# An attention kernel with its query halves side by side, and the products with ones fed by sums of probability tiles

## The chip, the cores and the metric

The kernel runs on one core of a Trainium2 chip. The metric is device time in microseconds (us) from launch to end, taken as the median over runs; 0.2% is about 6 us. The engines are TensorE (PE, and PEld for its weight loads), VectorE (DVE), ScalarE (ACT), GpSimd (POOL) and SyncE (SP), whose queue starts most DMAs. PSUM has eight banks here, each 128 x 512 float32. PE alone fills them, ACT and DVE read them.

## The reference, cut to what matters

Eight images of 256 channels and 32 x 32 = 1024 positions go through a normalisation and a first layer: attention with 8 heads of 32 channels over all 1024 positions, mixed with a fixed diffusion of the values. Then comes a second layer: an attention over a window of 7 positions, and a gated sum of 8 experts.

```python
qkv = einsum('bchw,oc->bohw', x, qkv_w) + qkv_b
attn = softmax(einsum('bnd,bmd->bnm', q, k) / sqrt(32))       # 64 matrices of 1024 x 1024
attn_out = einsum('bnm,bmd->bnd', attn, v)
out = alpha * attn_out + (1 - alpha) * (L_hat @ L_hat @ L_hat @ v)
x = x + (einsum('bchw,oc->bohw', out, proj_w) + proj_b)
# then, on tokens: t = t + window_attention(ln(t)); t = t + sum_e gate_e * expert_e(ln(t))
```

## The kernel before, in words

The first of two phases holds both attentions, the second the experts, which the change leaves alone. A loop over the 8 batches turns over 64 steps, called n or units: 4 pairs of heads times 16. A unit is one tile of 128 keys (t) against one half of the 512 + 512 queries, for the two heads of the pair.

In a step PE makes the transposed scores of the unit's two heads (`scores`, L888), one into bank 2 and one into bank 3 (`T[0]`, `T[1]`); ACT's `exps` (L1130) turns each into a tile of 128 x 512 probabilities. Softmax needs a shift for every query: PE also makes the scores the other way round for a later pair of heads (`row_scores`, L837) into banks 0 and 1 (`M`), and DVE takes the maxima over them (`row_max`, L1311), half a tile at a time. Which step does how many of these is the table `ROW_TILES`. PE turns the maxima (L845), DVE splits them, and a DMA puts them into the operands of the scores.

`attend` (L867) multiplies the probabilities with the values, and with a matrix of ones for the denominators. A product has 32 columns, so four lie side by side in the array: two heads' values and two heads' ones. Units run through all 8 key tiles of query half 0, then of half 1; bank 4 collects half 0 and bank 5 half 1 (`O`). `attend` is issued at odd steps, for two units at once. When a half is done, ACT copies denominators and values out (`drain_attended`, L1117 and L1118), DVE inverts the denominators in pieces (L1333), POOL or DVE multiplies and adds the diffusion (`mix_on`, L550 and L553), and ACT and DVE or POOL split the result into a high and a low part (L1123, L560) for the projection `project_mix`.

While banks 4 and 5 are not in use by `attend`, they also take the q and k projections (`project_qk`, L784, the tiles `K`), at the steps in `SECOND_QUAD_AT` and `FIRST_QUAD_AT`. ACT reads such a bank first (`qk_hi`, L1076), then DVE (`qk_lo`, L1254) frees it.

Beside all this, the second layer of the batch before runs in the same steps (`post`: window projections L981 and L1002, scores L1010, turn L1018, values L1026, layer norms L958, L966, L975). At the boundary between two batches PE makes the v projection, the projection of the folded input, the mix's projection and the diffusion (all L784). Every engine executes its own list in order, written out in the `turn_of_loop` functions; semaphores tie them together.

## Time and profile before

| | |
|---|---|
| median of 3 runs | 3156.84 us (3154.4 to 3157.4) |
| the profiled execution | 3153.49 us, its span 3151.9 us |
| granted TensorE clock over the span | 0.969 |
| busy: PE, DVE, ACT, POOL | 2940.3, 1838.8, 1581.6, 476.4 us |
| attention phase with its start and end | until some 2110 us of the span |

The span runs from the first to the last instruction of the program. Busy time is the union of an engine's instructions; matmuls are pipelined, so a PE that is always busy can still be held up for a part of that time. The granted clock is given as a share: 1.00 is 2.4 GHz, and the other level, 0.50, is 1.2 GHz; values between are means over a stretch.

### The profile page before, as it was taken

How to read it: one execution, taken by the hardware profiler on the slowest of the kernel's cores; microseconds unless marked ns; L12 is line 12 of the kernel's file. 1: busy time of each engine (PE TensorE's matmuls, PEld its weight loads, DVE VectorE, ACT ScalarE, POOL GpSimd, SP SyncE). 2: the span in 40 equal slices, each digit the busy share in tenths (PEclk: the TensorE clock that was granted, in tenths of full speed). 3: DMA queues.
4: the chain of work that ended last, by engine and by line, in shares of the span. 5: the costliest groups of instructions: out<-in, count | busy, mean ns of one | idle time of the engine just before them, and what ended most of it. 6: DMA issues, size and time to landing. Idle time of an engine off the chain costs nothing. (4 is left out here: it accounts for less than half of the span.)

```text
span 3151.9 us, 43262 instructions
## 1 busy us (share of the span) xinstructions
PE 2940.3 (93%) x15220; PEld 1949.0 (62%) x15220; DVE 1838.8 (58%) x3276; ACT 1581.6 (50%) x2876; POOL 476.4 (15%) x334
## 2 busy tenths in 40 slices
PE   4899999999999999999999997789999999999998
PEld 3434555555555555455455554568888888888887
DVE  3564565565565565565565553246666666666666
ACT  1444554554554554554554453335555555555554
POOL 3121222222222222222222102400000000000000
PEclk9998999999999999999999998869999999999999
DMA  3112114114114114113113113110000000000000
GB/s 104 34 21 68 21 21 108 21 21 108 21 21 108 21 21 108 21 25 105 21 25 91 21 21 94 67 42 21 34 7 33 13 33 33 7 33 18 28 20 13
DMA packets 40202, 130.63 MB, mean 41 GB/s; under 512 B 6728, under 2 KB 16080, under 8 KB 34768
## 3 DMA queue, kind: packets, MB, share of 16 engines
q1 hardware_dynamic: 35808, 112.59, 13.2%
q0 software_dynamic: 4208, 15.73, 1.9%
q8 instruction: 96, 1.57, 0.2%
q14 instruction: 90, 0.74, 0.1%
HBM read 43.89 MB, written 33.55 MB: 25 GB/s over the span
## 5 line engine op out<-in xcount | busy, mean ns | idle before, releaser
L1311 DVE TENSOR_REDUCE row_max<-bank 128x1 f32<-128x512 f32 x1024 | 658.3, 685 | 493.5 <-PE bank L837 492.3
L1130 ACT ACTIVATE prob<-bank 128x512 f32<-128x512 f32 x1024 | 557.2, 597 | 436.3 <-PE bank L888 433.4
L867 PE MATMUL bank<-prob,v 128*32 128x512 f32 x2048 | 512.9, 623 | 0.0
L867 PE MATMUL bank<-prob,ones 128*32 128x512 f32 x2048 | 512.2, 623 | 0.0
L837 PE MATMUL bank<-stack 96*128 96x512 f32 x1024 | 418.4, 462 | 73.7 <-DVE row_max L1311 29.7
L888 PE MATMUL bank<-stack 98*128 98x512 f32 x1024 | 398.5, 460 | 16.6 <-ACT prob L1130 11.5
L837 PEld LDWEIGHTS bank<-stack 96*128 96x128 f32 x1024 | 177.0, 191 | 352.4 <-DVE row_max L1311 167.1
L1770 ACT ACTIVATE z<-z,norm_shift,norm_scale 128x512 f32<-128x512 f32 x256 | 199.2, 778 | 259.1 <-DVE h_lo L1814 259.1
L1759 ACT ACTIVATE z<-z,norm_shift,norm_scale 128x512 f32<-128x512 f32 x256 | 198.9, 777 | 224.7 <-DVE h_lo L1801 166.0
L1801 DVE TENSOR_TENSOR h_lo<-z,h_hi 128x512 fp32r<-128x512 f32 x256 | 176.7, 690 | 225.6 <-ACT h_hi L1761 225.5
L888 PEld LDWEIGHTS bank<-stack 98*128 98x128 f32 x1024 | 186.6, 193 | 114.2 <-ACT prob L1130 54.4
L867 PEld LDWEIGHTS bank<-prob,v 128*32 128x32 f32 x2048 | 99.6, 112 | 236.9 <-issue 209.9
L1810 DVE TENSOR_TENSOR z<-z,gate 128x512 f32<-128x512 f32 x256 | 177.4, 693 | 117.0 <-ACT z L1770 117.0
L1691 PE MATMUL z<-x_hi,expert_w_hi 128*128 128x512 f32 x512 | 200.4, 391 | 3.4 <-DVE x_lo L1796 3.3
L1691 PE MATMUL sum<-h_hi,expert_w_hi 128*128 128x512 f32 x512 | 199.4, 389 | 2.7 <-DVE h_lo L1814 2.6
L1691 PE MATMUL z<-x_hi,expert_w_lo 128*128 128x512 f32 x512 | 200.1, 391 | 0.0
L1691 PE MATMUL z<-x_lo,expert_w_hi 128*128 128x512 f32 x512 | 200.0, 391 | 0.0
L1691 PE MATMUL sum<-h_lo,expert_w_hi 128*128 128x512 f32 x512 | 199.2, 389 | 0.0
L1691 PE MATMUL sum<-h_hi,expert_w_lo 128*128 128x512 f32 x512 | 199.2, 389 | 0.0
L1691 PE MATMUL z<-h_lo,expert_w_hi 128*128 128x512 f32 x512 | 199.2, 389 | 0.0
L1691 PE MATMUL z<-h_hi,expert_w_hi 128*128 128x512 f32 x512 | 199.2, 389 | 0.0
L1691 PE MATMUL z<-h_hi,expert_w_lo 128*128 128x512 f32 x512 | 199.2, 389 | 0.0
(198 smaller groups left out, 4871.1 us busy)
## 6 DMA issues: line engine op xcount, KB each, us to landing
stack<-qk_parts SPq DMA_DIRECT2D x192, 256.0 KB, 4.9
xin<-x SPq DMA_DIRECT2D x8, 1024.0 KB, 5.7
x<-x SPq DMA_DIRECT2D x8, 1024.0 KB, 4.9
tokens_after_attention<-x SPq DMA_DIRECT2D x8, 1024.0 KB, 3.9
tokens_normed<-xn_padded SPq DMA_DIRECT2D x8, 1024.0 KB, 8.1
x_normed<-tokens_normed SPq DMA_DIRECT2D x8, 1024.0 KB, 4.8
tokens<-tokens_after_attention SPq DMA_DIRECT2D x8, 1024.0 KB, 4.8
out<-tokens POOLq DMA_DIRECT2D x16, 512.0 KB, 3.2
```

The lines of the kernel that those rows point to most:

```text
L837: pe.matmul(M[half].tile[:, :], stack[s][0:SHIFT, 0, t * P:(t + 1) * P], stack[s][0:SHIFT, 1, half * HALF:(half + 1) * HALF], start=True, ...
L867: last = pe.matmul(O[half][col:col + HD, :], ones[:, 0:HD] if i else v[:, t, h * HD:(h + 1) * HD], prob[:, u % 4, ab, :], start=t == 0, st ...
L888: pe.matmul(T[ab].tile[:, :], stack[s][0:STACK, 1, t * P:(t + 1) * P], stack[s][0:STACK, 0, half * HALF:(half + 1) * HALF], start=True, st ...
L1130: act.activation(prob[:, u % 4, ab, :], T[ab].tile[:, :], ACT.Exp, scale=HEAD_SCALE)\
L1311: dve.tensor_reduce(mx[:, h % 2, t, half:half + 1], M[half].tile[:, :], AXX, ALU.max)\
L1691: last = pe.matmul(tile[:, :], w[:, e, which, k, o], r[:, k], start=start and k == 0 and j == 0, stop=stop and k == CT - 1 and j == 2)
L1759: act.activation(z1[:, :], Z1[m][:, :], ACT.Relu, scale=scale[:, 0, e, m:m + 1], bias=shift[:, 0, e, m:m + 1]).then_inc(z1_made, 1)
L1770: act.activation(z2[:, :], Z2[m][:, :], ACT.Relu, scale=scale[:, 1, e, m:m + 1], bias=shift[:, 1, e, m:m + 1]).then_inc(z2_made, 1)
L1801: dve.tensor_tensor(h1l[:, step % 2, m], z1[:, :], h1h[:, step % 2, m].bitcast(F32), ALU.subtract)\
L1810: dve.tensor_tensor(z2[:, :], z2[:, :], gate[:, e, tokens_of(half)], ALU.mult).then_inc(h2_gated, 1)
```

## The change

Units now alternate between the two query halves of one key tile (`unit_of`), and one `attend` takes both halves: its four products side by side are two heads times two halves of the values, all into bank 4. Bank 5 collects the denominators. For them, the probability tiles of two neighbouring key tiles are added, POOL adding those of half 0 and DVE those of half 1 (`sum_probs_on`), and `attend_sums` multiplies the sums with ones. Only the last group of a batch is multiplied without being added. There are six slots of probabilities now, four "even" and two "odd". Since banks 4 and 5 are always in use, the q and k projections get bank 3, the second score bank, and stand at odd steps. ACT takes the logarithm of the denominators as it drains them and one exponential of its negative afterwards; the reciprocals on DVE go. The attend of a batch's last key tile stands behind the first v projection of the next batch, the mix's projection behind the diffusion. The low part of the mix lies over the diffused values, and the DMA that adds up the normed tokens is waited for later, not by the engine that starts it.

```diff
-SECOND_QUAD_AT = dict(zip((0, 2, 4, 7), QK))
-FIRST_QUAD_AT = dict(zip((2 * UNITS + 2, 2 * UNITS + 4, 2 * UNITS + 6, 2 * UNITS + 10), QK))
+SECOND_QUAD_AT = dict(zip((3, 5, 7, 9), QK))
+FIRST_QUAD_AT = dict(zip((2 * UNITS + 3, 2 * UNITS + 5, 2 * UNITS + 7, 2 * UNITS + 9), QK))
+DRAIN_AT = {UNITS * (pair + 1) + 1: pair for pair in range(PAIRS - 1)}
+DRAIN_SUMS_AT = {UNITS * (pair + 1) + 3: pair for pair in range(PAIRS - 1)}
...
+        K = Uses(sem("quad_ready"), sem("quad_free"), bank[3], ["means"] + [(quad, *j) for quad in range(2) for j in QK])
...
         def unit_of(u):
-            return u // NT, u % NT
+            return u % 2, u // 2
+
+        def prob_at(pair, u):
+            group = 4 * pair + u // 4
+            return prob_even[:, 2 * (group % 2) + u % 2] if u % 4 < 2 else prob_odd[:, u % 2]
...
+        def sum_probs_on(eng, b, group, half):
+            pair, u = group // 4, 4 * (group % 4) + 2 + half
+            for ab in range(2):
+                T[ab].wait_drained(eng, b, ("score", pair, u))
+            eng.wait_ge(prob_used, FREE + b * ROUNDS + 2 * group + 1)
+            even = prob_at(pair, u - 2)
+            eng.tensor_tensor(even, even, prob_at(pair, u), ALU.add).then_inc(prob_summed[half], 1)
...
+            def attend(b, n):
+                pair, t = divmod(n, NT)
                 for ab in range(2):
+                    T[ab].wait_drained(pe, b, ("score", pair, 2 * t + 1))
                 if t == 0:
+                    pe.wait_ge(attended_out, FREE + 2 * (b * PAIRS + pair))
+                for half in range(2):
                     for ab in range(2):
                         h = 2 * pair + ab
+                        col = (2 * half + ab) * HD
+                        last = pe.matmul(O[0][col:col + HD, :], v[:, t, h * HD:(h + 1) * HD],
+                                         prob_at(pair, 2 * t + half)[:, ab, :], start=t == 0, stop=t == NT - 1,
+                                         tile_position=(0, col))
                 last.then_inc(prob_used, 1)
...
+            def attend_ones(b, pair, u, first, final):
+                for half in range(2):
+                    for ab in range(2):
+                        col = (2 * half + ab) * HD
+                        last = pe.matmul(O[1][col:col + HD, :], ones[:, 0:HD], prob_at(pair, u + half)[:, ab, :],
+                                         start=first, stop=final, tile_position=(0, col))
+                last.then_inc(sums_used, 1)
...
                     T[ab].wait_free(pe, b, ("score", pair, u))
+                    if ab and quad_used is not None:
+                        K.wait_drained(pe, *quad_used)
...
-                    for j in range(4):
+                    project_v(b, 0)
+                    attend(b - 1, ROUNDS - 1)
+                    attend_sums(b - 1, GROUPS - 1)
+                    for j in range(1, 4):
                         project_v(b, j)
                     for j in range(4):
                         project_fold(b, j)
-                    project_mix(b - 1)
                     for j in range(4):
                         diffuse(b, j // 2, j % 2)
+                    project_mix(b - 1)
...
-                    if u % 2 and n > 1:
-                        for last in (n - 2, n - 1):
-                            attend(b, *divmod(last, UNITS), ahead)
-                    elif u % 2:
-                        attend(b, 0, 0, ahead)
+                    if n % 2 and n >= 3:
+                        attend(b, (n - 3) // 2)
+                    if n % 4 == 3 and n >= 7:
+                        attend_sums(b, (n - 7) // 4)
...
+            def invert_sums(b, quad):
+                act.wait_ge(sums_out, FREE + 2 * (b * PAIRS + 2 * quad + 2))
+                act.activation(den[:, :], den[:, :], ACT.Exp, scale=-1.0).then_inc(inverted, 1)
...
                 if with_post:
-                    for piece in range(RECIPS):
-                        invert_sums(b - 1, 1, 1, piece)
+                    vf_lo(b, 0)
+                    mix_on(dve, b - 1, 1, 0)
+                    vf_lo(b, 1)
                     mix_on(dve, b - 1, 1, 1)
+                    vf_lo(b, 2)
                     mix_lo_on(dve, b - 1, 1, 0)
-                    for j in range(4):
-                        vf_lo(b, j)
-                        if j == 0:
-                            mix_lo_on(dve, b - 1, 1, 1)
+                    vf_lo(b, 3)
+                    mix_lo_on(dve, b - 1, 1, 1)
                     residual(b - 1)
```

Two places of PE's list and one of DVE's show how instructions move. In each row the name left of the arrow is written, those right of it are read; `bank` is a PSUM bank. First PE in the second batch, steps 2 and 3, before the change. `stack_57` and `stack_58` are the operands of the two heads' scores, `stack_59` that of the row scores.

```order
L888 MATMUL bank<-stack_57 128x512 [waits score0_free]
L888 MATMUL bank<-stack_58 128x512 [waits score1_free]
L784 MATMUL bank<-xn_hi,qkv_w_hi 128x512 [waits quad1_free]
L784 MATMUL bank<-xn_hi,qkv_w_lo 128x512
L784 MATMUL bank<-xn_lo,qkv_w_hi 128x512
L784 MATMUL bank<-xn_hi,qkv_w_hi 128x512
L784 MATMUL bank<-xn_hi,qkv_w_lo 128x512
L784 MATMUL bank<-xn_lo,qkv_w_hi 128x512
L837 MATMUL bank<-stack_59 128x512 [waits max0_free]
L837 MATMUL bank<-stack_59 128x512 [waits max1_free]
```

The projection waits for a bank of its own, and nothing behind it waits for that bank.

PE in the second batch, steps 3 and 4, with the change; the scores' operands are `stack_58` and `stack_59` there, that of the row scores `stack_60`.

```order
L915 MATMUL bank<-stack_58 128x512 [waits score0_free]
L915 MATMUL bank<-stack_59 128x512 [waits score1_free]
L871 MATMUL bank<-prob_even,v 32x512 [waits attended_out,score1_free,score0_free]
L871 MATMUL bank<-prob_even,v 32x512 x3
L850 MATMUL bank<-stack_60 128x512 [waits max0_free]
L850 MATMUL bank<-stack_60 128x512 [waits max1_free]
L798 MATMUL bank<-xn_hi,qkv_w_hi 128x512 [waits quad_free,score1_free]
...
L798 MATMUL bank<-xn_lo,qkv_w_hi 128x512
L915 MATMUL bank<-stack_58 128x512 [waits score0_free]
L915 MATMUL bank<-stack_59 128x512 [waits quad_free,score1_free]
```

The projection now waits for the second score bank, and the next unit's second score product waits for the projection's bank to be free.

DVE at the boundary of two batches, before the change: reciprocals, the mix of the last query half, then four subtractions on the folded v (`v_folded_lo`) with the low part of the mix between.

```order
L1333 RECIPROCAL denominators<-denominators 128x128 [waits attended_out]
L1333 RECIPROCAL denominators<-denominators 128x128 x3
L550 TENSOR_TENSOR attended<-attended,denominators 128x512 [waits inverted_sums,attended_out,mix_made]
L553 TENSOR_TENSOR v_diffused<-attended,v_diffused 128x512 [waits vd_made,scaled_made]
L560 TENSOR_TENSOR mix_parts<-v_diffused,mix_parts 128x512 [waits mixl_made,mixh_made]
L1302 TENSOR_TENSOR v_folded_lo<-bank,v_folded_hi 128x512 [waits vfh_made]
L560 TENSOR_TENSOR mix_parts<-v_diffused,mix_parts 128x512 [waits mixl_made,mixh_made]
L1302 TENSOR_TENSOR v_folded_lo<-bank,v_folded_hi 128x512 [waits vfh_made] x3
```

The same place with the change.

```order
L1355 TENSOR_TENSOR v_folded_lo<-bank,v_folded_hi 128x512 [waits vfh_made]
L553 TENSOR_TENSOR attended<-attended,denominators 128x512 [waits inverted_sums,attended_out,mix_made]
L556 TENSOR_TENSOR v_diffused<-attended,v_diffused 128x512 [waits vd_made,scaled_made]
L1355 TENSOR_TENSOR v_folded_lo<-bank,v_folded_hi 128x512 [waits vfh_made]
L553 TENSOR_TENSOR attended<-attended,denominators 128x512 [waits inverted_sums,attended_out,mix_made]
L556 TENSOR_TENSOR v_diffused<-attended,v_diffused 128x512 [waits vd_made,scaled_made]
L1355 TENSOR_TENSOR v_folded_lo<-bank,v_folded_hi 128x512 [waits vfh_made]
L563 TENSOR_TENSOR mix_lo<-v_diffused,mix_hi 128x512 [waits mixl_made,mixh_made]
L1355 TENSOR_TENSOR v_folded_lo<-bank,v_folded_hi 128x512 [waits vfh_made]
```

The reciprocals are gone, and the mix of both halves stands between the subtractions that free the score banks.

## Rows read from the trace of the kernel before

**Rows 1.** The page: each engine's busy us, share of the span, instructions.

```profile
PE 2940.3 (93%) x15220; PEld 1949.0 (62%) x15220; DVE 1838.8 (58%) x3276; ACT 1581.6 (50%) x2876; POOL 476.4 (15%) x334
```

**Rows 2.** Stretches: batch 0, steady, experts; length, busy PE, PEld, DVE, ACT, POOL, clock.

```profile
97.00:291.00 194.00, 171.55 (x825) 70.54 (x823) 108.41 (x186) 90.70 (x158) 35.02 (x23) 0.91 0.16 36
1022.00:1233.00 211.00, 199.56 (x1142) 106.41 (x1140) 128.30 (x250) 115.02 (x244) 50.18 (x35) 0.99 0.14 34
2110.00:3152.00 1042.00, 1030.82 (x4547) 852.75 (x4545) 682.37 (x1092) 554.77 (x771) 11.72 (x16) 1.00 0.06 22
```

**Rows 3.** Groups by line: busy us, mean ns, idle before in us, its releasers.

```profile
L1311 DVE TENSOR_REDUCE row_max<-bank 128x1 f32<-128x512 f32 x1024 | 658.3, 685 | 493.5 <-PE bank L837 492.3 <-DVE shift_parts L1325 0.2
...
L888 PEld LDWEIGHTS bank<-stack 98*128 98x128 f32 x1024 | 186.6, 193 | 114.2 <-ACT prob L1130 54.4 <-issue 29.2 <-DMA stack<-shift_parts 14.0
...
L837 PEld LDWEIGHTS bank<-stack 96*128 96x128 f32 x1024 | 177.0, 191 | 352.4 <-DVE row_max L1311 167.1 <-issue 133.7 <-DVE shift_parts L1325 21.0
```

**Rows 4.** PE's timeline (start, us, instruction, [wait]): a burst of one unit, then two.

```profile
1027.37 0.62 PE L867 MATMUL bank<-prob,v 128*32 128x512 f32 x2
...
1028.37 0.50 PE L837 MATMUL bank<-stack 96*128 96x512 f32 x1
...
1062.49 0.62 PE L867 MATMUL bank<-prob,v 128*32 128x512 f32 x2
...
1064.34 0.50 PE L837 MATMUL bank<-stack 96*128 96x512 f32 x1
```

**Rows 5.** Groups by line: durations on DVE, POOL and ACT.

```profile
L1333 DVE RECIPROCAL denominators<-denominators 128x128 f32<-128x128 f32 x128 | 117.5, 935 | 26.5 <-ACT attended L1118 24.9 <-DVE shift_parts L1325 1.4
...
L654 POOL TENSOR_TENSOR xn_lo<-xin,xn_hi 128x1024 fp32r<-128x1024 f32 x16 | 37.8, 2367 | 46.4 <-ACT xn_hi L1086 46.4
...
L1176 ACT ACTIVATE squares_or_block<-xn_padded 128x1024 f32<-128x1024 f32 x32 | 33.9, 1058 | 19.8 <-DVE xn_padded L1405 19.0
...
L1796 DVE TENSOR_TENSOR x_lo<-x_normed,x_hi 128x1024 fp32r<-128x1024 f32 x16 | 19.5, 1219 | 1.7 <-ACT x_hi L1784 1.7
...
L550 DVE TENSOR_TENSOR attended<-attended,denominators 128x512 f32<-128x512 f32 x8 | 5.5, 692 | 0.5
```

**Rows 6.** Timeline: a q/k projection in a steady loop with its readers.

```profile
1038.77 0.39 PE L784 MATMUL bank<-xn_lo,qkv_w_hi 128*128 128x512 f32 x1
1039.01 1.73 PE L966 MATMUL bank<-mean_c,squares_or_block 128*128 128x1 f32 x15
1039.20 0.69 ACT L1076 ACTIVATE qk_parts<-bank,qkv_bias 128x512 fp32r<-128x512 f32 x1 [1.73 <-PE bank L784]
1039.92 0.75 DVE L1254 SCALAR_TENSOR_TENSOR qk_parts<-bank,qkv_bias,qk_parts 128x512 fp32r<-128x512 f32 x1 [1.43 <-ACT qk_parts L1076]
...
1059.58 1.03 PE L1002 MATMUL bank<-window_w,xn_padded 128*120 128x256 f32 x4
1060.26 0.82 PE L888 MATMUL bank<-stack 98*128 98x512 f32 x2
```

**Rows 7.** Timeline of PE at a boundary; then the copies and residuals by line.

```profile
1004.22 0.28 PE L784 MATMUL bank<-qkv_w_hi,fold_hi 128*128 128x256 f32 x1
...
1005.63 0.28 PE L784 MATMUL bank<-qkv_w_hi,fold_hi 128*128 128x256 f32 x1
...
1007.21 0.38 PE L784 MATMUL bank<-qkv_w_hi,fold_hi 128*128 128x256 f32 x1
...
L1342 DVE SCALAR_TENSOR_TENSOR x<-bank,proj_bias,x 128x512 f32<-128x512 f32 x32 | 24.0, 751 | 19.0 <-PE bank L784 18.9
L1103 ACT ACTIVATE v_folded_hi<-bank 128x512 fp32r<-128x512 f32 x32 | 19.1, 598 | 30.1 <-PE bank L784 30.0
```

**Rows 8.** Timeline: a projection whose subtraction came late.

```profile
901.91 0.39 PE L784 MATMUL bank<-xn_lo,qkv_w_hi 128*128 128x512 f32 x1
...
903.44 1.29 DVE L1311 TENSOR_REDUCE row_max<-bank 128x1 f32<-128x512 f32 x2 [0.63 <-PE bank L837]
904.64 0.74 DVE L1254 SCALAR_TENSOR_TENSOR qk_parts<-bank,qkv_bias,qk_parts 128x512 fp32r<-128x512 f32 x1
```

252 lines of the change are left out of this document (131 added, 121 removed).

## The prediction

> **What bounds the kernel now.** I read the page first. TensorE (PE) is busy for 93% of the span, no other engine for more than 58% [rows 1]. The table of stretches tells the parts apart: from 2110 us on PE is busy for 1030.8 of 1042 us at a granted clock of 1.00, and the change touches nothing there, so it can act on some 2080 us alone. A steady turn over the 64 steps of one batch takes 211 us, with PE at 199.6, DVE at 128.3, ACT at 115.0 and POOL at 50.2 us [rows 2]. This busy PE isn't PE at its peak. In the grouped rows weight loads for the row scores idle 352 us, 167 of them until DVE's maximum, and DVE itself waits 492 us for PE: the two hand two PSUM banks to and fro, so PE is the bound on average, and a short wait for DVE or ACT stands in many steps [rows 3].
>
> How much a shorter PE programme brings is seen in batch 0, which lacks the window attention of the batch before: its loop issues 825 PE instructions where a steady turn issues 1142, 28% fewer, but takes 194 us and not 211, 8% less. Its granted clock is 0.91 and not 0.99 [rows 2]: time on the lower of the two levels, 1.2 instead of 2.4 GHz, took back part of the gain, and waits for DVE took more. So what is taken from PE isn't all taken from the time, and I charge for that below.
>
> **The change part by part.** Ones and values. A burst of two units today (16 instructions of L867) runs from 1062.49 to the next product at 1064.34, 1.85 us; a burst of one unit from 1027.37 to 1028.37, 1.00 us [rows 4]. One unit is thus 0.85 us, and getting in and out of a burst 0.15. A batch has 64 units now. Then it has 32 value products for both halves at once and 17 products with ones (15 over sums, two for the last group), 49 pieces of the same four column groups and the same 0.85 us. 15 pieces less, in 8 batches 120 x 0.85 = **-102 us**. The bursts stay 32 in number, so nothing is saved or added at their edges.
>
> The sums themselves. POOL adds 120 tiles of 128x1024; its nearest row is 2.37 us, 284 us in all. Its add of a group can begin when the value product of step 4g+3 is over, and the ACT instruction that needs it belongs to step 4g+6: two steps of 211/64 = 3.3 us lie between, so I cost it at nothing; without that cover each add would show up to 2.37 us. DVE adds 120 tiles at 1.22 (the nearest row with two SBUF inputs), 146 us, and eight more pairs of mixing at 1.38, 11 us; it loses 128 reciprocals at 0.935, 120 us [rows 5]. That is 37 us more on an engine at 61%. I charge **+5** (bounds -9, if the reciprocals of steps 58 to 61 held PE up, to +37): most adds fall where DVE waits for PE; the one at step 13 falls behind the channel statistics, and there the saved 0.85 us isn't collected. On ACT the copies of the denominators become logarithms of the same shape, and 16 exponentials of 128x1024 come new; the nearest row is 1.06 us [rows 5]. ACT is at 55%, and they stand two steps ahead of what needs them: nothing (bounds 0 and 17).
>
> The projections of q and k. Today they write banks 4 and 5, which are free for units on end, and PE goes straight on: six products, then 1039.01, while ACT copies until 1039.89 and DVE subtracts until 1040.67 [rows 6]. Now they write bank 3, which is also the second score bank. The second score product of the next unit must wait for DVE's subtraction. From the start of the last of the six, 1038.77, to DVE's end is 1.90 us, and PE would issue its next after 0.24. What lies between as cover is read from the order: the first score product alone (0.24) at steps 3 and 41, a pair of row products (0.47) more at 5, and pieces of window attention at the others, 0.3 to 0.9 each (the four at 1059.58 take 0.68 [rows 6]), both at 7. The waits come to 1.4, 1.0, 0.2, 0.8 and 1.1, 0.5, 0.8, 1.4, together 7.1 us a batch. While PE waits, DVE and ACT catch up: I take back 2 for waits for them that go, and add 0.4 for the even steps (2 above all) that lose the six products as cover. 5.5 x 8 = **+44** (bounds 10, and 100 if DVE comes late, see below).
>
> The boundary between batches. The products of the mix now stand behind the diffusion, and DVE's mixing stands between its four subtractions on the folded v. One fold of 12 products takes 1.41 us [rows 7]. From the end of the first, DVE has its first subtraction done after 1.5 us (ACT's copy 0.60 [rows 7], DVE's 0.69 [rows 5] and the way), then two mixing instructions of 0.69 before the second: 3.6; two more and the third: 5.7; mix and the fourth: 7.1. PE wants the bank of the second for fold 3 at 2.8 and waits 0.8, wants all four at 5.1 and waits 2.0; today it waits 0.2 in this place (1007.21 is 1.58 after 1005.63, not 1.41) because the reciprocals are over by then and the mix products cover [rows 7]. Then the residuals, 0.75 each, come directly ahead of the first row maxima instead of beside the diffusion: 0.9 more. 3.5 x 7 = **+25** (bounds 0 and 35).
>
> Start and clock. The first four projections now share one bank, one more wait, at most the 1.90 us from above: **+2**. Steps with a short burst give PE less to do, and waits in their place are what batch 0 shows; if the steady clock goes from 0.99 to 0.985, that is 1 us a batch: **+8** (bounds 0, and 60 at 0.95, halfway to batch 0).
>
> The sum is -102 + 5 + 44 + 25 + 2 + 8 = -18. Against the profiled execution's 3153.5 us that is 3135.5; the median of the runs shown, 3156.8, is 3.3 above that execution, so I put the time at **3139 us**.
>
> **The rivals.** *The saving is collected nearly whole*: the waits at bank 3 take the place of those for DVE and ACT that stand there now (167 us and 54 us of weight loads held up [rows 3] speak for it; batch 0 against). Then 44 and 25 shrink to their lower ends, 10 and 0, and -102 + 5 + 10 + 2 + 8 = -77: 3080.
>
> *Nothing left*: in batch 0 PE is busy 28 us less and the turn is 17 us shorter [rows 2], so some 60% of what PE loses is time. That makes 61 of the 102 us, against 5 + 44 + 25 + 2 = 76, of which up to 20 may be the same waits counted twice: 3148 to 3168.
>
> *Bank 3 costs more than the ones save*: DVE's subtraction isn't always prompt. At 902.30 the projection is over and DVE's subtraction ends at 905.38, 3.1 us later, since row maxima stand ahead of it [rows 8]. If half of the 64 come as late, PE waits 32 x 1.6 = 51 more: -18 + 51 = +33, 3190. It decides from a mean wait per projection of 5.5/8 + 18/64 = 1.0 us on. For it speaks that adds of DVE stand ahead of it in steps 5, 9, 37 and 41; against, that the subtraction was moved ahead of the next step's maxima.
>
> *DVE and POOL keep each other from working.* Both would now add at the same time, each from two tiles in SBUF. In the trace of before, DVE's instructions with two SBUF inputs (0.69, at the boundary) never meet one of POOL's, so no row shows it. If they exclude each other, POOL is at work for (50.2 + 15 x 2.37) of some 205 us, 42%; each of DVE's 15 adds and 4 mixes waits 0.42 x 1.2 = 0.5 us, 9.5 a batch, 76 in all, of which half would be on PE's path: 3177. The Trainium skill, "SBUF — State Buffer", section "SBUF: two separate sides", states just that: VectorE with two SBUF inputs and a GpSimd instruction that reads SBUF hold one pair of ports in turn, and the loser is blocked for the whole instruction. By that rule this rival is the forecast with 38 us on top; no run here shows it yet.
>
> That the ones aren't halved can be left out: the order has 68 products with ones a batch where there were 128.
>
> **How the numbers follow.** The forecast (3100 to 3150) 0.36; nearly whole 0.14; nothing left 0.14; bank 3 0.24; exclusion, or a clock nearer to batch 0's, 0.12. A measurement of this kernel tells about 0.2% (6 us) from no change. Faster 0.50, same 0.14, slower 0.36. The range goes from the nearly whole saving, 3080, to the case of bank 3 with some of the last one, 3200.
>
> **What would show it.** The bursts: a pair of units at 0.86 + 0.15 and 1.72 + 0.15 us in turn, and products with ones at 1088 instructions instead of 2048. Bank 3: a score product's weight load idle until DVE's subtraction, some 0.7 to 1.0 us, eight times a batch. The boundary: a gap of 2 us ahead of the first diffusion product. DVE's adds at 1.22 us if nothing excludes them, longer or late if it does. The steady turn's granted clock: 0.98 or more. The forecast is wrong if the turn of 211 us becomes 200 or less, or longer than it was.

## The result, and the profile after

The changed kernel takes 3231.39 us (median of 4 runs, 3227.93 to 3235.46); the kernel before took 3155.9 in the runs beside it. The ratio is 1.024, 95% interval 1.0222 to 1.0257: 76 us slower, where 18 us faster had been forecast, and outside the range. The profiled execution took 3229.58 us, with a span of 3228.0 and a mean granted clock of 0.948 (before 0.969).

The page's busy times, as in [rows 1]:

```profile
PE 2917.0 (90%) x14260; PEld 1959.6 (61%) x14260; DVE 1921.1 (60%) x3284; ACT 1601.5 (50%) x2892; POOL 776.6 (24%) x439
```

PE has 960 instructions less and is busy only 23 us less. The table of stretches, with the columns of [rows 2]: the loop of batch 0, that of batch 1, two later ones, and the experts.

```profile
103.00:310.00 207.00, 173.26 (x681) 70.17 (x679) 116.02 (x189) 91.24 (x157) 76.22 (x38) 0.82 0.15 35
339.00:550.00 211.00, 188.41 (x998) 102.99 (x996) 142.32 (x254) 114.97 (x242) 87.18 (x46) 0.98 0.14 34
579.00:796.00 217.00, 194.93 (x998) 108.72 (x996) 142.28 (x254) 115.14 (x242) 87.23 (x46) 0.94 0.14 33
1070.00:1287.00 217.00, 195.12 (x1000) 109.11 (x998) 142.76 (x254) 115.09 (x242) 87.14 (x46) 0.94 0.14 33
...
2187.00:3228.00 1041.00, 1029.94 (x4543) 852.33 (x4541) 682.31 (x1092) 553.82 (x770) 11.71 (x16) 1.00 0.06 22
```

The experts are as before. A steady loop issues some 1000 instead of 1142 PE instructions and takes 217 us instead of 211; that of batch 0 takes 207 instead of 194. Groups by line, columns as in [rows 3]: DVE's maxima, the adds, both scores' weight loads, and the score products themselves.

```profile
L1364 DVE TENSOR_REDUCE row_max<-bank 128x1 f32<-128x512 f32 x1024 | 659.3, 685 | 401.0 <-PE bank L850 398.9 <-DVE shift_parts L1378 0.2
L915 PE MATMUL bank<-stack 98*128 98x512 f32 x1024 | 427.8, 479 | 71.3 <-DVE qk_parts L1307 54.1 <-ACT prob_odd L1174 6.2 <-ACT prob_even L1174 5.8
...
L571 POOL TENSOR_TENSOR prob_even<-prob_even,prob_odd 128x1024 f32<-128x1024 f32 x120 | 287.4, 2395 | 782.7 <-PE bank L871 780.0 <-ACT prob_odd L1174 2.7
...
L915 PEld LDWEIGHTS bank<-stack 98*128 98x128 f32 x1024 | 197.9, 204 | 200.5 <-issue 106.8 <-ACT prob_odd L1174 34.8 <-ACT prob_even L1174 30.4
...
L571 DVE TENSOR_TENSOR prob_even<-prob_even,prob_odd 128x1024 f32<-128x1024 f32 x120 | 196.1, 1634 | 17.7 <-ACT prob_odd L1174 11.0 <-PE bank L871 5.6
L850 PEld LDWEIGHTS bank<-stack 96*128 96x128 f32 x1024 | 184.4, 199 | 372.0 <-DVE row_max L1364 155.1 <-issue 145.4 <-DVE shift_parts L1378 31.4
```

Against [rows 3], the idle time ahead of score weights has grown from 114.2 to 200.5 us and that ahead of row-score weights from 352.4 to 372.0; 54.1 us of PE's own waits end with the subtraction at bank 3. A DVE add takes 1.63 us, not 1.22.

To see where the time went, I split the time from each PE instruction's start to the next one's into three: *work*, what such an instruction usually takes at the full clock when nothing is waited for (0.233 us a score product, 0.85 us a piece of values or ones); *clock*, what a stretch at the lower level adds to that, at most as much again; and *wait*, the rest. It is an estimate, since what is usual has to be chosen; the differences between kernels hang on that choice less than the parts do. "Ones over all tiles" is *all_ones* below, "15 units less in before" *fifteen_units_less_in_before*. Means over the loops of batches 1 to 6, in us:

| kernel | loop | work | clock | wait | of it ahead of row scores, scores | boundary | loop of batch 0 |
|---|---|---|---|---|---|---|---|
| before | 212.8 | 168.0 | 1.4 | 43.4 | 27.1, 7.6 | 23.5 | 194.2 |
| changed | 216.6 | 152.7 | 8.3 | 55.7 | 31.2, 15.5 | 28.7 | 207.2 |
| ones over all tiles | 217.0 | 165.3 | 1.0 | 50.7 | 27.0, 14.4 | 28.9 | 209.4 |
| no adds | 212.5 | 152.6 | 7.0 | 53.0 | 29.2, 14.5 | 28.7 | 197.3 |
| 15 units less in before | 207.6 | 155.1 | 4.5 | 48.0 | 30.5, 8.6 | 23.5 | 183.5 |

From the first instruction to the start of batch 7 the trace of before shows 1708.6 us and that of after 1782.4. By these sums the 74 us between are, but for rounding: work -107 in the loops; clock +51; waits in the loops +92 (62 ahead of scores, 26 ahead of row scores, 5 ahead of ones in batch 0); boundaries +31, of which 14 are the last pieces that moved there; the start +7, and -1 up to the first loop.

### The profile page after: what moved, and what is told of

It reads as the page before. It is cut to its first block and busy times, and to the rows that moved or that the text cites. A ratio compares the mean times of both kernels' runs of the same rounds, so it can differ in the third digit from the quotient of the medians.

```text
span 3228.0 us, 41922 instructions
## 1 busy us (share of the span) xinstructions
PE 2917.0 (90%) x14260; PEld 1959.6 (61%) x14260; DVE 1921.1 (60%) x3284; ACT 1601.5 (50%) x2892; POOL 776.6 (24%) x439
## 3 DMA queue, kind: packets, MB, share of 16 engines
q1 hardware_dynamic: 35536, 111.54, 12.8%
## 5 line engine op out<-in xcount | busy, mean ns | idle before, releaser
L850 PE MATMUL bank<-stack 96*128 96x512 f32 x1024 | 425.2, 476 | 97.4 <-DVE row_max L1364 39.9
L915 PE MATMUL bank<-stack 98*128 98x512 f32 x1024 | 427.8, 479 | 71.3 <-DVE qk_parts L1307 54.1
L571 POOL TENSOR_TENSOR prob_even<-prob_even,prob_odd 128x1024 f32<-128x1024 f32 x120 | 287.4, 2395 | 782.7 <-PE bank L871 780.0
L1174 ACT ACTIVATE prob_even<-bank 128x512 f32<-128x512 f32 x512 | 281.2, 598 | 265.1 <-PE bank L915 264.1
L850 PEld LDWEIGHTS bank<-stack 96*128 96x128 f32 x1024 | 184.4, 199 | 372.0 <-DVE row_max L1364 155.1
L1174 ACT ACTIVATE prob_odd<-bank 128x512 f32<-128x512 f32 x512 | 280.6, 596 | 202.0 <-PE bank L915 198.9
L915 PEld LDWEIGHTS bank<-stack 98*128 98x128 f32 x1024 | 197.9, 204 | 200.5 <-issue 106.8
L1719 POOL DMA_DIRECT2D out<-tokens x16 | 11.7, 732 | 1069.5 <-DVE tokens L1871 1069.5
L571 DVE TENSOR_TENSOR prob_even<-prob_even,prob_odd 128x1024 f32<-128x1024 f32 x120 | 196.1, 1634 | 17.7 <-ACT prob_odd L1174 11.0
```

Of the source, the lines that this page charges most:

```text
L571: eng.tensor_tensor(even, even, prob_at(pair, u), ALU.add).then_inc(prob_summed[half], 1)
L850: pe.matmul(M[half].tile[:, :], stack[s][0:SHIFT, 0, t * P:(t + 1) * P], stack[s][0:SHIFT, 1, half * HALF:(half + 1) * HALF], start=True, ...
L915: pe.matmul(T[ab].tile[:, :], stack[s][0:STACK, 1, t * P:(t + 1) * P], stack[s][0:STACK, 0, half * HALF:(half + 1) * HALF], start=True, st ...
L1174: act.activation(prob_at(pair, u)[:, ab, :], T[ab].tile[:, :], ACT.Exp, scale=HEAD_SCALE)\
L1719: pool.dma_start(out_v[b, :, :, tokens_of(half)], tok[:, :, tokens_of(half)]).then_inc(out_stored, 16)
```

## The experiments

Each was timed beside the kernel before, whose own time differs by some us from one series of runs to the next, so I compare ratios. A ratio of 0.001 is 3.15 us. The changed kernel stands at 1.0240. Diffs are cut at `...`.

### What is the saving worth?

*half_ones_in_before*, a first try on the kernel before:

```diff
-                for i in range(2):
+                for i in range(2 if t % 2 else 1):
...
-                                         prob[:, u % 4, ab, :], start=t == 0, stop=t == NT - 1, tile_position=(0, col))
+                                         prob[:, u % 4, ab, :], start=t == i, stop=t == NT - 1, tile_position=(0, col))
```

> The kernel before, without the products of ones for every second key tile (the denominators then hold half of the sum); nothing else is moved. PE loses 32 x 2 of its four column groups' shares a batch, 32 x 0.43 = 13.6 us, 109 us in all: the saving of the change without its layout. If PE's work is the time: 3156 - 109 = 3047. By the ratio of batch 0 (60%): 3091. Theory A (the granted clock falls where bursts become short, and DVE and ACT are late instead): 3110 to 3156, with a steady clock of 0.97 or less.

Measured: 3147.6, ratio 0.9992 (0.9971 to 1.0013): nothing. That lies in Theory A's range, but not for its reason: PE's bursts got hardly shorter, so it didn't test what I meant. PE's timeline, columns as in [rows 4], a burst of a whole unit and one that lacks its ones:

```profile
1034.63 0.62 PE L867 MATMUL bank<-prob,v 128*32 128x512 f32 x2
...
1035.51 1.03 PE L867 MATMUL bank<-prob,v 128*32 128x512 f32 x4
1036.47 0.73 PE L837 MATMUL bank<-stack 96*128 96x512 f32 x2
```

The whole burst takes 1036.47 - 1034.63 = 1.84 us, as in [rows 4]; the unit with half its products takes 0.96 to the next product, hardly less than the 1.00 of a burst of one whole unit there. Four groups of 32 columns run side by side, and two take nearly as long as four. So a unit must go as a whole: hence the change's new layout, and this run.

*fifteen_units_less_in_before* drops every fourth unit's products (the end of a sum and the semaphore move with them):

```diff
-                for i in range(2):
+                for i in range(2) if u % 4 != 3 or 16 * pair + u == ALL_UNITS - 1 else ():
...
```

> The kernel before, with 15 of a batch's 64 units left out of the products with values and ones (every fourth; their scores and exponentials stay): bursts of one unit and of two in turn, as in the change, and the same 15 x 0.85 = 12.75 us a batch less, 102 us in all, with the layout of before. What is the saving worth by itself? If PE's work is the time: 3054. By the ratio that batch 0 of before shows (60%): 3095. By the ratio between the changed layout with 64 and with 49 pieces and no adds (3236.5 and 3196.7, 40 of 102 us): 3116.

Measured: 3105.62, ratio 0.9847 (0.9806 to 0.9888): 48 us of the 102 (35 to 61 by the interval), between the last two times expected. The table shows where the rest went: of 12.9 us less work in a loop, 3.1 came back as lower clock and 4.6 as waits, most ahead of row scores.

*all_ones* has the change's layout without its sums; each odd step has one piece of values and one of ones:

```diff
+                    if n % 4 == 1 and n >= 5:
+                        attend_odd(b, (n - 5) // 4)
...
-                    if n % 4 == 1 and n >= 5:
-                        sum_probs_on(dve, b, (n - 5) // 4, 1)
```

> The changed kernel without adds and with ones over every probability tile: those of the odd tiles at steps 4g+5, those of the even ones at 4g+7, so each odd step has a burst of 1.72 us. Layout, bank 3 and boundary are those of the change. PE gets 15 pieces of 0.85 us a batch back, 102 us in all. Theory A (the saving was paid back by the granted clock and by waits in the steps whose burst became short): the clock rises from 0.948 to 0.96 or more and the time stays within 3190 to 3260. Theory B (PE's work is the time, and the loss comes from bank 3 and the boundary alone): 102 us on top of the kernel without adds, 3270 to 3330.

Measured: 3236.5, ratio 1.0277 (1.0226 to 1.0329). The clock is 0.966, and the time in Theory A's range: 102 us more PE work than the changed kernel has, and no adds, give the same time. Against *no adds* below, the 102 us cost 0.0122, some 38 us (17 to 60 by the two intervals). And against the kernel before, with the same number of pieces, all of the change but its sums, the layout for short, costs 87 us (71 to 104).

### The adds

*no_adds*:

```diff
-            eng.tensor_tensor(even, even, prob_at(pair, u), ALU.add).then_inc(prob_summed[half], 1)
+            eng.sem_inc(prob_summed[half], 1)
```

> The changed kernel without the 240 adds themselves: their waits and the products with ones stay, which now read the even tiles alone (that part of the sum is left out). PE's list is that of the changed kernel, word for word. Theory A (the adds hurt: DVE's add stands ahead of the row maxima at steps 13, 17, 21 and 25 and is held up by POOL, 1.63 us instead of 1.22): the row products wait about 4 us a batch less and the clock recovers a part with it, so 3231 falls by 30 to 70 us, to 3160 to 3200. Theory B (waits at bank 3, the boundary and the clock decide; the adds are hidden): a fall of less than 15 us, 3216 or more.

*gpsimd_adds_alone* and *dve_adds_alone* do this for one half (`if half == 0:` and `if half == 1:` ahead of the add):

> The changed kernel with GpSimd's 120 adds and without DVE's (the sums of half 1 keep their even tile alone; waits and products stay). With the kernel without adds (3197) and the changed one (3231) it makes three of four cases. Theory A (the loss of the adds is DVE's work ahead of the row maxima, made longer by GpSimd): 3185 to 3203, as without any adds. Theory B (GpSimd's adds, or waits for their sums, cost by themselves): 3210 to 3231.

> The changed kernel with DVE's 120 adds and without GpSimd's. The adds of DVE should then take 1.22 us but where GpSimd's other work meets them. Theory A (exclusion: the 0.42 us that a mean add of 1.63 us is longer are the loss, 50 us of DVE in all): 3195 to 3212. Theory B (an add ahead of the maxima costs as much at 1.22 us, since it is its place that counts): 3216 to 3232.

*pool_adds*:

```diff
+                    if group >= 0 and half == 1:
+                        sum_probs_on(pool, b, group, 1)
...
-                    if n % 4 == 1 and n >= 5:
-                        sum_probs_on(dve, b, (n - 5) // 4, 1)
```

> The changed kernel with both adds on GpSimd, 240 of 2.4 us, none on DVE. Theory A (of the 35 us by which the kernel without adds was faster, most is DVE's: 120 adds of 1.63 us ahead of row maxima, 53 of them lengthened by GpSimd to 2.16 us on average): 3195 to 3212. Theory B (it is the wait of ACT's exponentials for the sums; GpSimd, now with twice the adds, is later still): 3231 to 3270.

*adds_late* moves the two lines that call DVE's add behind the step's maxima and `qk_lo`:

> The changed kernel with DVE's add of a step behind that step's maxima and subtractions instead of ahead of its last maxima; nothing else. Theory A (it costs because it stands ahead of maxima that PE waits for, at steps 13, 17, 21 and 25): a large part of the 45 us that moving it to GpSimd gave, 3190 to 3210. Theory B (it is DVE's time as such, 24 us a batch with GpSimd's share in it): 3215 to 3240.

| adds | median | ratio, interval |
|---|---|---|
| none | 3196.73 | 1.0155 (1.0109 to 1.0201) |
| GpSimd's alone | 3193.92 | 1.0130 (1.0104 to 1.0156) |
| DVE's alone | 3215.70 | 1.0209 (1.0187 to 1.0232) |
| both, as changed | 3231.39 | 1.0240 (1.0222 to 1.0257) |
| all 240 on GpSimd | 3186.00 | 1.0103 (1.0067 to 1.0139) |
| DVE's behind the maxima | 3306.43 | 1.0480 (1.0443 to 1.0516) |

GpSimd's adds cost nothing that shows by themselves, even twice as many. DVE's cost 0.0054, 17 us, without GpSimd's beside them, and 0.0110, 35 us, with them (1 to 33 and 25 to 45 by the intervals). That is Theory A of *no_adds*, *gpsimd_adds_alone* and *pool_adds*, though the last came out below its range. Part of DVE's cost is exclusion. DVE, then GpSimd, then PE in the changed kernel:

```profile
1085.66 1.22 DVE L571 TENSOR_TENSOR prob_even<-prob_even,prob_odd 128x1024 f32<-128x1024 f32 x1
...
1162.88 3.41 DVE L571 TENSOR_TENSOR prob_even<-prob_even,prob_odd 128x1024 f32<-128x1024 f32 x1
```

```profile
1160.51 4.70 POOL L666 TENSOR_TENSOR xn_lo<-xin,xn_hi 128x1024 fp32r<-128x1024 f32 x2
```

```profile
1164.53 0.27 PE L858 MATMUL bank<-ident,row_max_whole 128*8 128x128 f32 x1
1166.86 0.99 PE L850 MATMUL bank<-stack 96*128 96x512 f32 x2 [2.05 <-DVE shift_parts L1378]
```

GpSimd's row holds two instructions; the second starts 0.03 us ahead of DVE's add and ends at 1165.21; the add ends at 1166.29, 1.08 later, as if it had only begun there, and the row product behind waits 2.05 us. Of the 43 adds that begin while a GpSimd instruction runs and outlast it, 42 end 1.08 to 1.09 us behind its end. Paired this way, the 53 adds of DVE that overlap a GpSimd instruction take 2.16 us in the mean, the 67 others 1.21, while DVE's maxima and subtractions on a PSUM bank are no longer beside GpSimd than alone (684 ns either way for the maxima). With GpSimd's adds gone the mean is 1.50:

```profile
L572 DVE TENSOR_TENSOR prob_even<-prob_even,prob_odd 128x1024 f32<-128x1024 f32 x120 | 179.4, 1495 | 17.7 <-ACT prob_odd L1177 11.0 <-PE bank L874 5.6
```

Most of the lengthening thus comes from GpSimd's older work, the splits and unfolds. The ratios give the step from DVE's adds alone to both 0.0031, 10 us, with intervals that overlap; that exclusion exists is shown, the price of GpSimd's adds in it is only bounded: 0 to some 20 us. DVE's alone lie between the ranges of their two theories, at the edge of B; as their mean is still 1.50 us, the run doesn't part the place of the add from what lengthens it. The Trainium skill, "SBUF — State Buffer", section "SBUF: two separate sides", calls the pair of ports that VectorE and GpSimd share an exclusive lock, held for the whole instruction. These rows agree, with the add's end 1.08 us behind that of GpSimd's instruction.

The kernel before had a row for it too: a small DVE instruction with two SBUF inputs, once a batch. Alone it took 0.16 us; in a steady batch 0.88, until GpSimd's instruction was over (1075.16 + 1.27 = 1076.43; its own end is 1076.46). DVE alone, DVE beside GpSimd, and GpSimd:

```profile
26.15 0.16 DVE L1297 SCALAR_TENSOR_TENSOR gbias<-gmean,grstd 128x2 f32<-128x2 f32 x1 [0.85 <-POOL grstd L662]
...
1075.58 0.88 DVE L1297 SCALAR_TENSOR_TENSOR gbias<-gmean,grstd 128x2 f32<-128x2 f32 x1 [0.16 <-DVE shift_parts L1325]
```

```profile
1075.16 1.27 POOL L689 TENSOR_TENSOR unfolded_y<-y_folded_or_parities 128x512 f32<-128x512 f32 x1
```

*adds_late* went the wrong way, against both theories. Its loop waits 64.9 us (55.7 as changed): the add now stands ahead of the next step's first maxima and of the window attention's mask, and the steps behind it (6, 14, 42 and 49 to 54) wait instead. The waits at steps 18, 21 and 25 do shrink, from 4.8 to 2.3 us a batch, as Theory A had it, but the others grow by more. Neither of the two places tried on DVE is free.

### Bank 3

PE's timeline of steps 3 and 4 of the changed kernel, then ACT's and DVE's instruction in it:

```profile
1078.85 1.07 PE L871 MATMUL bank<-prob_even,v 128*32 128x512 f32 x8
1079.84 0.73 PE L850 MATMUL bank<-stack 96*128 96x512 f32 x2
...
1081.66 0.40 PE L798 MATMUL bank<-xn_lo,qkv_w_hi 128*128 128x512 f32 x1
1081.89 0.40 PE L915 MATMUL bank<-stack 98*128 98x512 f32 x1
1083.71 0.47 PE L915 MATMUL bank<-stack 98*128 98x512 f32 x1 [1.42 <-DVE qk_parts L1307]
```

```profile
1082.09 0.69 ACT L1103 ACTIVATE qk_parts<-bank,qkv_bias 128x512 fp32r<-128x512 f32 x1 [1.76 <-PE bank L798]
```

```profile
1082.81 0.75 DVE L1307 SCALAR_TENSOR_TENSOR qk_parts<-bank,qkv_bias,qk_parts 128x512 fp32r<-128x512 f32 x1 [1.14 <-ACT qk_parts L1103]
```

A burst of one piece takes 0.99, as forecast. After the first score product PE waits 1.42 us for ACT and DVE in turn (forecast 1.4). *k_early* issues `project_qk` directly behind the burst, and `qk_lo` ahead of the last maxima:

```diff
+                    if n in SECOND_QUAD_AT:
+                        T[1].wait_drained(pe, b, ("score", pair, u))
+                        project_qk(b, 1, *SECOND_QUAD_AT[n])
                     if pair + 1 < PAIRS or ahead:
...
                             row_scores(to[0], to[1] + r // NT, r % NT)
...
```

> The changed kernel with the q and k projections of an odd step directly behind its burst, ahead of the row products, and DVE's subtraction ahead of the last maxima; so row products and pieces of window attention lie between a projection and the score product that waits for bank 3. Theory A (bank 3 costs what the traces show: score products wait 15 us in a steady loop instead of 7.5, 27 in that of batch 0 instead of 13): most of that goes, 3231 becomes 3170 to 3200. Theory B (the wait only moves: the projection itself waits for the step's second exponential, and the row maxima come later): 3215 to 3245.

Measured: 3281.64, ratio 1.0406 (1.0366 to 1.0447), worse than either theory. Waits of one steady batch in its trace:

```profile
PE bank L915 <- DVE qk_parts L1307: 3.9, 3, 1.6
```

```profile
PEld bank L798 <- ACT prob_even L1174: 4.2, 3, 1.7
```

The wait at the score product goes from 6.6 to 3.9 us, but the projection waits for ACT's exponential, the whole loop gets 7 us longer, and clock takes 10.9.

*k_split* puts the row products between the two score products of the next step:

```diff
                     if ab and quad_used is not None:
+                        between()
                         K.wait_drained(pe, *quad_used)
```

> The changed kernel with the projections where they are, but in the step behind one the row products (and a turn, if there is one) stand between the two score products, ahead of the wait for bank 3, so that PE has 0.5 to 0.9 us to do in it. Theory A (the wait for DVE's subtraction is PE's loss at bank 3, and anything that fits in between is gained): score products wait 8 to 10 us in a steady loop instead of 15, and 15 instead of 27 in that of batch 0; with the clock that comes back 3231 becomes 3175 to 3205. Theory B (the second score product then starts no earlier or later, ACT's exponential with it, and the wait shows at the next step): 3215 to 3245.

Measured: 3227.27, ratio 1.0208 (1.0157 to 1.0258), no clear gain: the waits ahead of scores fall from 15.5 to 12.1 in the loop, those ahead of row scores rise from 31.2 to 33.2 (Theory B).

### The boundary

PE's timeline there: the start of the last folded projection, its last product, and the first of the diffusion.

```profile
1055.26 0.39 PE L798 MATMUL bank<-qkv_w_hi,fold_hi 128*128 128x256 f32 x1 [0.24 <-DVE v_folded_lo L1355]
...
1056.66 0.28 PE L798 MATMUL bank<-qkv_w_lo,fold_hi 128*128 128x256 f32 x1
1058.50 0.36 PE L798 MATMUL bank<-diffusion_hi,v_folded_hi 128*128 128x256 f32 x1 [1.57 <-DVE v_folded_lo L1355]
```

The waits of 0.24 and 1.57 stand where 0.8 and 2.0 were forecast. *mix_later* gives DVE's subtractions precedence:

```diff
-                    vf_lo(b, 0)
-                    mix_on(dve, b - 1, 1, 0)
-                    vf_lo(b, 1)
...
+                    for j in range(4):
+                        vf_lo(b, j)
+                    for half in range(2):
+                        mix_on(dve, b - 1, 1, half)
```

> The changed kernel with DVE's four subtractions on the folded v ahead of its mixing at the boundary (and ACT's copies of the mix between those of the diffusion). Theory A (the boundary's wait of 3.5 us is that for these subtractions): the boundary goes from 28.8 to 25.8 to 26.5 us, 7 x 2.6 = 18 us: 3208 to 3218. Theory B (the mix then comes late for its own projection behind the diffusion, or the row maxima do): 3225 to 3240.

Measured: 3225.86, ratio 1.0234 (1.0191 to 1.0277). The boundary goes from 28.7 to 28.2 only: DVE's order was not the main cause. *v_between* keeps that order and moves two v projections behind the folded ones:

```diff
-                    for j in range(1, 4):
-                        project_v(b, j)
+                    project_v(b, 1)
                     for j in range(4):
                         project_fold(b, j)
+                    for j in range(2, 4):
+                        project_v(b, j)
```

> The changed kernel with the last two v projections (2.8 us) moved between the folded ones and the diffusion at the boundary, where the mix's projection stood before the change, and DVE's subtractions ahead of its mixing. Theory A (what the boundary lost is not DVE's order, which gave 0.7 of 5.3 us, but the products that covered the way from the last folded projection over ACT and DVE to the diffusion): the boundary goes from 28.8 to 25.3 to 26.3 us, 7 x 3 = 21 us: 3203 to 3217. Theory B (the v projections wait for the same banks): 3222 to 3235.

Measured: 3230.97, ratio 1.0241 (1.0205 to 1.0277), the time of Theory B; the boundary is 28.1 us. (The run also changes the order ahead of batch 0, whose loop begins at 108.8 us instead of 102.9, so its time says less than its boundary.) The wait had moved to the third folded projection:

```profile
1050.28 0.39 PE L800 MATMUL bank<-qkv_w_hi,fold_hi 128*128 128x256 f32 x1 [1.64 <-DVE v_folded_lo L1361]
```

ACT makes its logarithms and exponential of the denominators, 2.3 us, ahead of the copies that start this bank's release. Only with those copies first (*four_repairs*, below) does the wait go: PE's list of waits at that run's boundary has one line.

```profile
PE bank L802 <- DVE v_folded_lo L1372: 0.2, 1, 0.2
```

The boundary is 26.9 us there, 25.1 of it work. So two things hold PE up: nothing covers the way over ACT and DVE, and ACT's new work stands in that way. ACT's order was not tried without the moved projections, so that it takes both is argued, not shown.

### The clock

Four stretches of the changed kernel, at steps 4 and 5, 13, 17 and 18, and 25 and 26 of one batch; then the same steps of the kernel before. The third column from the end is the granted clock.

```profile
1081.90:1093.40 11.50, 10.08 (x41) 6.62 (x40) 4.62 (x7) 3.12 (x6) 4.70 (x3) 0.70 0.01 2
1118.80:1127.80 9.00, 7.24 (x35) 4.87 (x33) 7.74 (x23) 2.73 (x8) 0.71 (x1) 0.81 0.00 0
1132.20:1142.90 10.70, 7.89 (x39) 5.67 (x40) 4.25 (x7) 9.47 (x18) 5.91 (x5) 0.86 0.58 119
1162.60:1170.20 7.60, 5.55 (x23) 3.33 (x22) 6.11 (x9) 2.77 (x7) 2.61 (x2) 0.80 0.01 1
```

```profile
1036.20:1045.70 9.50, 8.66 (x50) 4.97 (x48) 5.18 (x10) 2.86 (x5) 4.50 (x3) 1.00 0.01 3
1068.50:1076.20 7.70, 6.60 (x42) 3.58 (x40) 6.89 (x22) 3.19 (x9) 1.72 (x2) 1.00 0.00 1
1080.60:1089.40 8.80, 7.06 (x48) 4.62 (x48) 2.96 (x6) 8.52 (x16) 2.58 (x2) 1.00 0.66 136
1108.10:1114.00 5.90, 5.09 (x31) 2.35 (x30) 2.60 (x5) 3.54 (x7) 0.00 (x0) 1.00 0.01 1
```

These are steps with a short burst (5, 13, 17, 25) or its successor, in which PE also waits for DVE: in each of the four the lower level begins 0.3 to 1.5 us behind the end of a wait, of 1.42, 1.53, 1.74 (this one for ACT) and 2.05 us.

Two runs part the layout from the short bursts. *all_ones* has the layout, its waits ahead of scores (14.4 us a loop) and 50.7 us of waits in all, but long bursts, and the clock takes 1.0 us a loop, no more than in the kernel before. *no_adds* has the same layout and 53.0 us of waits with short bursts, and the clock takes 7.0; over all their runs the granted clock is 0.962 to 0.973 and 0.945 to 0.953. So the layout's waits alone didn't lower the clock; taking work out did, here by 6.0 us a loop and in the old layout by 3.1. The adds bring another 1.3.

What the lower level costs is seen without any edit: batch 1 and the later ones run the same list, with 152.7 us of work and 55.1 to 57.0 of waits, but batch 1 had a clock of 0.98 and took 211 us, the others 0.94 or less and 217 to 220. *fill* puts work into the gaps:

```diff
+                    if ab == 0 and quad_used is not None:
+                        again(b, pair, u, AGAIN.get(16 * pair + u, 0))
...
+                        if n in FILL:
+                            T[0].wait_drained(pe, b, ("score", pair, u))
+                            again(b, pair, u, FILL[n])
```

> The changed kernel with 57 score products a batch given twice or more, at the places where PE waits most: into the first score bank at steps 4, 6, 8, 10, 36, 38, 40 and 42 (before the wait for bank 3) and at 13, 17, 18, 21 and 25 (before the row products). They change no value and cost 57 x 0.233 = 13.3 us of PE a batch, nearly all in time in which it waits. Theory A (waiting lowers the clock, and the lower clock costs some 6 to 9 us a batch): the steady clock rises from 0.94 to 0.97 or more and the time falls to 3180 to 3215, although PE does more. Theory B (the clock doesn't follow what PE does in these places): the clock stays at 0.94 and the time is 3231 to 3290.

Measured: 3233.58, ratio 1.0261 (1.0218 to 1.0305). In the loops 13.2 us more work, 5.0 less clock, 7.4 less wait: the same time. The clock followed the work, against Theory B; the time didn't fall, against Theory A. *fill_smaller* is the same with smaller numbers in `AGAIN` and `FILL`:

> The kernel with repeated score products again, with 40 of them a batch instead of 57, 9.3 us of PE: those left out lay in the first run at places where they held up PE (step 17, a part of 21, 25 and 35 to 42). In that run the time stayed where it was with 13.3 us more work a batch, as the clock's share fell from 9.2 to about 2.7 us and the waits by 7. Theory A (the lower clock is a loss of its own, which work in the gaps takes back): 3190 to 3222, faster than the changed kernel with 74 us more of PE work. Theory B (what it gives back it takes elsewhere): 3225 to 3240.

Measured: 3239.69, ratio 1.0279 (1.0254 to 1.0303). Theory A falls: in neither placement did idle work give back more time than it took.

### Repairs together

*pool_split_between* is *pool_adds*, *k_split* and *v_between* in one; *four_repairs* adds ACT's order at the boundary; *six_repairs* adds the old order ahead of batch 0 and four banks for the first four projections; *five_repairs* is that without *k_split*. The diff is the fourth repair, ACT's order:

```diff
+                    vf_hi(b, 0)
+                    vf_hi(b, 1)
                     drain_sums(b - 1, PAIRS - 1)
+                    vf_hi(b, 2)
+                    vf_hi(b, 3)
                     invert_sums(b - 1, 1)
```

> Three repairs of the changed kernel at once: both adds on GpSimd, row products between the score products behind a projection, and the last v projections between fold and diffusion. Theory A (the three losses are independent and each gives what its own place shows: 45, about 35, about 20): 3120 to 3150, under the kernel before. Theory B (steps go at the pace of the hand-over of banks between PE, DVE and ACT, and the gains overlap): 3160 to 3190.

> The three repairs together (3162.7) and a fourth: ACT's copies of the folded v ahead of its logarithms and its exponential of the denominators at the boundary. In the run with the v projections between fold and diffusion the wait of 1.6 us had moved to the third folded projection, since ACT's 2.3 us of logarithms and exponential stood ahead of the copies that free its bank. Theory A: the boundary goes from 28.4 to 25.5 to 26 us, 7 x 2.6 = 18 us, 3140 to 3150, under the kernel before. Theory B (mix or diffusion wait instead): 3158 to 3170.

> The four repairs, with the order of the v and folded projections before the first batch as it was, and the first four projections in four banks instead of one. In the trace of the four repairs a steady batch takes 233 us, 3 less than in the kernel before, but the stretch from the start to the second batch 312 instead of 291. Theory A (10 to 13 of these 21 us come from these two places): 3148 to 3157, no slower than the kernel before. Theory B (the loss is in the loop of batch 0, whose eight waits at bank 3 nothing covers): 3158 to 3168.

> The same without the row products between the score products, which alone gave 4 us within the noise. Theory A (with DVE relieved of its adds the gap at bank 3 is worth filling): 3170 to 3185, 15 to 30 us above the other. Theory B (the second score product that comes late costs what the gap gains): within 8 us of the other.

| kernel | median | ratio, interval | loop, boundary, loop of batch 0 |
|---|---|---|---|
| pool_split_between | 3162.68 | 1.0014 (0.9988 to 1.0041) | 207.4, 28.4, 193.5 |
| four_repairs | 3164.46 | 1.0051 (1.0030 to 1.0072) | 206.2, 26.9, 203.3 |
| six_repairs | 3152.21 | 1.0001 (0.9980 to 1.0021) | 210.4, 27.0, 197.2 |
| five_repairs | 3169.37 | 1.0048 (1.0030 to 1.0067) | 210.6, 26.9, 196.8 |

The first two lie in the ranges of their Theory B, *six_repairs* in that of Theory A; *five_repairs* is 17 us above it, as its Theory A had it. The fourth repair made the boundary shorter and the time no shorter. Together the repairs take back all 76 us and no more: a kernel with 102 us less PE work as fast as the one before. Apart, *pool_adds* gave 43 us and the two others nothing that can be told; with it they gave 28 more. The row products between the scores, worth nothing clear on the changed kernel, are worth some 15 us here (*six_repairs* against *five_repairs*). Between single traces the clock moves a loop by 4 us, so the last column only orients. No version beat the kernel before.

## Why the prediction was wrong

The step that failed is the price of the saved work: the sum took all 102 us of it as time, with 8 us back for the clock, where the runs give less than half of it. Three steps between timed kernels lead from before to the change; their intervals are some 16 to 22 us to either side.

| step | forecast | measured |
|---|---|---|
| the layout (before to *all_ones*) | 44 + 25 + 2 = +71 | +87 |
| the saving, clock included (*all_ones* to *no_adds*) | -102 + 8 = -94 | -38 |
| the adds (*no_adds* to changed) | +5 | +27 |
| sum | -18 | +76 |

So 56 of the 94 us between forecast and result are the price of the saving, 22 the adds, 16 the layout.

- **Bursts: counted right, priced wrong.** 1088 products with ones (1024 and 64 in the trace), 0.99 us for a short burst, 12.8 us less work a batch with the moved pieces. But "120 x 0.85 = -102" took PE's work for time. In the old layout it is worth 48 us, in the new one 38, with intervals that overlap. I had the sign of this in batch 0 (28 us less busy, 17 less time), but used it as a rival only, not as the price.
- **The clock term, +8 with a steady clock of 0.985, is the largest miss of a term.** It was 0.94, and the clock's part grew by 51 us up to batch 7, within the stated bounds of 0 to 60 but at their other end. A part of this is the same loss as that of the bursts, seen from the other side: in *fifteen_units_less_in_before* 3.1 of the 7.7 us a loop that were not collected are clock. The two must not be added.
- **Bank 3, +44: the gross right, the discount wrong.** PE's waits for DVE's subtraction were 6.6 us in a steady batch against 7.1; over the run 54.1 us in 53 waits. But I took back 2 us a batch for other waits that would vanish; none did, row-score waits grew. And batch 0, which has no window attention to cover them, waits 14 us more, not 5.5. Together +62 ahead of scores up to batch 7. The rival "bank 3" was to decide from a mean of 1.0 us per projection on: the 54.1 us are 0.9 for each of the 60 in the loops, and the 62 us 1.1 for each of the 56 up to batch 7. So its size came about, but not by its mechanism, late subtractions.
- **The adds: half right.** GpSimd's are hidden, as forecast. ACT's new work, put at nothing, shows at the boundary and was not tried alone. DVE's +5 was too low: 17 us without GpSimd's adds, 35 us with them, near the bound of 37. "Most adds fall where DVE waits for PE" was argued from DVE's idle share; in the steps with adds (13, 17, 25) PE waits for DVE.
- **Exclusion: the mechanism of the rival is there** (0.42 us longer in the mean, 0.5 forecast), the price of GpSimd's adds in it 0 to some 20 us, less than the 38 given. "No row shows it" was wrong: L1297 of the kernel before, shown above, met GpSimd seven times out of eight.
- **The boundary, +25: size near, reason wrong.** The waits grew by 2.9 us each, 20 us over seven. DVE's mixing between the subtractions made 0.5 us of this (*mix_later*); of the rest, 1.3 us go with the cover that left with the mix's projection and with ACT's new work (*four_repairs*), and some 1.1 us stay.
- **The start, +2:** 7 us; two more waits of 1.6 us, and 3.6 us ahead of the first projection, which every variant of the changed kernel has and no run explains. Variants with the same order there differ by 4 us (batch 0 begins between 52 and 56 us).
- **The range** (3080 to 3200) treated as alternatives what adds up: bank 3, DVE's adds and the clock all came together, and the clock fell in the steps where short bursts and waits met.

Left open: whether waits make the short bursts dearer in the new layout (6.0 us of clock a loop against 3.1 in the old one), as single traces differ by 4 us and no run had short bursts without the waits at bank 3 in the new layout. That those waits cost time is read from the rows and from *six_repairs* against *five_repairs*; no run took them away alone.

## What to carry to other kernels

When two engines hand a few banks to and fro, a busy share of 93% doesn't make PE's work the time: take the worth of a saving from a stretch that already has less work, and leave the work out in the old kernel first, which here would have told 48 us before any layout was made. Price a layout change by itself, with the saving undone, since this one cost 87 us. A price that no row seems to show may stand in a small one. And costs that strike the same steps add up, so a range over rivals must hold their sum.

## What the runs showed that was not expected

Two column groups of 32 take nearly as long as four (0.96 against 1.00 us to the next product). DVE adds with two SBUF inputs wait out a GpSimd instruction whole (3.41 us instead of 1.22), while its reads of PSUM don't. And 102 us more of PE work in place of the adds, spread evenly over the steps, left the time where it was (3236.5 and 3231.4), with the loops' clock part at 1.0 instead of 8.3 us.
